# Second self attention: exponentials signalled in halves, projections between the two halves of the transposes

**Trace summary.** One profiled execution on the slowest core, in us unless ns is written; L12 is line 12 of the kernel. 1 busy time (PEld: TensorE's weight loads), 2 busy tenths in 40 slices (PEclk: granted clock), 3 DMA queues, 4 the chain that ended last, 5 costly groups with the idle time before them and its releaser, 6 DMA issues. The chain is left out here.

```text
span 2979.3 us, 95994 instructions
## 1 busy us (share of the span) xinstructions
PE 2584.0 (87%) x30306; PEld 2052.2 (69%) x30307; DVE 1857.3 (62%) x5306; ACT 1760.9 (59%) x6384; POOL 1398.7 (47%) x2914
## 2 busy tenths in 40 slices
PE   4999999799999999638777896999999799999995
PEld 4899898566666666427555775777777678888884
DVE  2666665566666666515322444777777658888886
ACT  2666666355555555201333664778787667888884
POOL 0333333233333333170466445676666536666665
PEclk7999999799999999868888997999999999999998
DMA  5222222211111111011222221111111111111100
GB/s 144 68 72 73 70 73 62 51 39 37 37 37 37 37 37 30 23 58 48 65 62 64 65 63 44 48 47 43 48 45 45 31 35 30 31 31 29 30 26 12
DMA packets 252209, 143.26 MB, mean 48 GB/s; under 512 B 33568, under 2 KB 246048, under 8 KB 252064
## 3 DMA queue, kind: packets, MB, share of 16 engines
q1 hardware_dynamic: 243360, 123.45, 14.9%
q0 software_dynamic: 8704, 17.97, 1.8%
HBM read 84.41 MB, written 48.51 MB: 45 GB/s over the span
## 5 line engine op out<-in xcount | busy, mean ns | idle before, releaser
L1649 ACT ACTIVATE pr<-psT 120x512 f32<-120x512 f32 (+1 forms) x512 | 277.9, 595 | 276.6 <-PE psT L1555 276.6
L1260 ACT ACTIVATE pr<-psS,small 128x128 f32<-128x128 f32 x1024 | 363.3, 380 | 125.3 <-DVE small L1331 102.0
L1694 DVE TENSOR_REDUCE small<-psS 128x4 f32<-128x992 f32 x256 | 303.2, 1185 | 91.2 <-PE psS L1559 91.2
L1545 PE MATMUL psT<-cross_Qm,cross_xf 32*120 32x512 f32 (+1 forms) x1024 | 305.6, 639 | 33.7 <-DVE cross_xoT L1742 30.4
L2199 POOL DMA_INDIRECT results<-experts_ob,experts_xb x144 | 137.8, 957 | 225.2 <-ACT experts_ob L2046 206.7
L1260 ACT ACTIVATION_READ_ACCUMULATOR pr<-psS,small 128x1 f32 x1024 | 223.3, 218 | 0.0
L2166 DVE SCALAR_TENSOR_TENSOR experts_bgh<-experts_bth,psS 128x256 f32<-128x256 f32 x144 | 60.6, 421 | 233.4 <-ACT experts_bth L2038 160.1
L1550 PE MATMUL psS<-cross_xf,cross_Qm 32*128 32x248 f32 x1024 | 193.1, 427 | 0.5 <-DVE small L1694 0.5
L1032 POOL TENSOR_SCALAR pr<-pr,small 128x120 f32<-128x120 f32 x512 | 179.1, 366 | 25.0 <-DVE small L985 25.0
L1331 DVE TENSOR_REDUCE small<-psS 128x8 f32<-128x1024 f32 x128 | 156.7, 1224 | 45.3 <-PE psS L1225 42.3
L1190 PE MATMUL psT<-ident,pr 128*128 128x128 f32 x1024 | 140.7, 281 | 48.0 <-ACT pr L1260 48.0
(11 more groups left out here) (344 smaller groups left out, 7902.7 us busy)
## 6 DMA issues: line engine op xcount, KB each, us to landing
self_parts<-results SPq DMA_DIRECT2D x64, 192.0 KB, 2.4
slots<-blank SPq DMA_DIRECT2D x18, 520.0 KB, 4.3
experts_xb<-slots SPq DMA_DIRECT2D x144, 65.0 KB
self_near<-in_x SPq DMA_DIRECT2D x128, 64.0 KB, 1.9
between<-self_xo SPq DMA_DIRECT2D x128, 64.0 KB, 1.6
cross_x<-between SPq DMA_DIRECT2D x128, 64.0 KB, 1.8
cross_res<-between SPq DMA_DIRECT2D x128, 64.0 KB, 1.8
cross_cx<-in_ctx SPq DMA_DIRECT2D x128, 60.0 KB, 1.8
```

The costliest lines, as they stand in the source:

```text
L1260: last = act.activation(pr[e.slot % 4][:, cols], K.S[e.slot % 2][:, cols], ACT.Exp, bias=nmax[e.slot % 4][:, n:n + 1], accum_out=tot[k.slo ...
L1545: pe.matmul(T[0:size, 512 * n:512 * n + 512], xf[t.slot][rows(g), every][:, places[ck]], Qm[t.slot][rows(g), :], start=True, stop=False)
L1649: act.activation(PT[k][0:sizes[ck], half], T[0:sizes[ck], half], ACT.Exp).then_inc(exped, 1)
L1694: dve.tensor_reduce(out, src, AX.X, ALU.max, negate=True).then_inc(maxed, 1)
```

**Starting point.**

| | us |
|---|---|
| median of three runs | 2987.14 (2982.65 to 2993.84) |
| the profiled execution's own time | 2981.14 |
| span of its profile | 2979.3 |
| TensorE busy (matmul) | 2584.0 (87%) |
| VectorE busy | 1857.3 (62%) |
| ScalarE busy | 1760.9 (59%) |
| GpSimd busy | 1398.7 (47%) |

**Task.**

```python
def _L1_attn_ref(x, w_qkv, w_out):
    qkv = x @ w_qkv
    q, k, v = jnp.split(qkv, 3, axis=-1)
    ...
    q = _apply_rope(q, cos, sin)
    k = _apply_rope(k, cos, sin)
    scores = jnp.einsum('bhqd,bhkd->bhqk', q, k) * scale
    scores = jnp.where(causal, scores, jnp.finfo(scores.dtype).min)
    attn = jax.nn.softmax(scores, axis=-1)
    out = jnp.einsum('bhqk,bhkd->bhqd', attn, v)
    out = out.transpose(0, 2, 1, 3).reshape(B, S, D)
    return out @ w_out
...
x = _layernorm(x + _L1_attn_ref(x, L1_attn_w_qkv, L1_attn_w_out), axis=-1)
```

**Change tried.** ScalarE now signals `exped` twice for each unit, behind the fourth and behind the eighth exponential, and every wait on `exped` counts two signals a unit. TensorE's eight transposes become two calls of `turn_half`: the first four wait for the first signal and stand where all eight stood, the other four wait for the second signal and stand behind the projections (of either step), ahead of the mask's matmuls. ScalarE's copy of the second half of the transposes moves from behind the second exponential of the next unit to behind the fourth.

```diff
+                def turn_half(t, half):
+                    if t.live:
+                        need(pe, exped, t.done(2, half + 1))
+                        need(pe, pT_sb[half], (t - 1).done())
+                        for n in range(4):
+                            last = pe.transpose(W[half][:, n * P:(n + 1) * P],
+                                                pr[t.slot % 4][:, (4 * half + n) * P:(4 * half + n + 1) * P], K.ident[:])
+                        last.then_inc(pT_ps, 1)
+
                 def step(u):
                     t, j, i = u - 2, u.slot % units, item(u)
                     b, a = i + 1, i + 2
-                    if t.live:
-                        need(pe, exped, t.done())
-                        for half in range(2):
-                            need(pe, pT_sb[half], (t - 1).done())
-                            for n in range(4 * half, 4 * half + 4):
-                                last = pe.transpose(W[half][:, (n % 4) * P:(n % 4 + 1) * P],
-                                                    pr[t.slot % 4][:, n * P:(n + 1) * P], K.ident[:])
-                            last.then_inc(pT_ps, 1)
+                    turn_half(t, 0)
                     if j == 0 and b.live:
...
                         last.then_inc(shared_ps, 1)
+                    turn_half(t, 1)
                     if u.live:
-                        need(pe, exped, (u - 2).done())
+                        need(pe, exped, (u - 2).done(2))
...
                     for n, (g, m) in enumerate(heads((u.slot - 1) % units)):
-                        if t.live and n == 2:
+                        if t.live and n == 4:
                             need(act, O_ps, (t - 2).done(J))
                             need(act, pT_ps, t.done(2))
                             act.copy(pT[t.slot % 2][:, 512:1024], W[1][:]).then_inc(pT_sb[1], 1)
...
-                    if e.live:
-                        last.then_inc(exped, 1)
+                            if n % 4 == 3:
+                                last.then_inc(exped, 1)
...
-                            need(dve, exped, t.done())
+                            need(dve, exped, t.done(2))
...
-                        need(dve, exped, (u - 4).done())
+                        need(dve, exped, (u - 4).done(2))
```

**Estimate beforehand.** The prediction took the order of TensorE's queue to set the time in the second self attention. Removing 64 waits of 0.74 us saves 47 us, less about 5: 42 off 2987, so 2945 us, between 2930 and 2972.

**Outcome.** Change in run time: -1.8%.

| | before | after |
|---|---|---|
| median, us | 2988.04 (2981.55 to 2993.84, 8 runs) | 2932.69 (2926.32 to 2936.26, 8 runs) |
| ratio to before, 95% interval | | 0.9817 (0.9803 to 0.9831) |
| span of the profile, us | 2979.3 | 2927.9 |
| first to last exponential of the stage, us | 549.5 (1821.0 to 2370.5) | 496.6 (1820.0 to 2316.6) |

The kernel is 55 us faster. In the two profiled executions the spans differ by 51.4 us and the stage of the second self attention by 52.9 us, so the gain lies in that stage.

A forecast was written before the change was run, and what follows sets the result against it.

The forecast's parts named there:

- four transposes could start early, and the projections would cover the rest: TensorE, second self attention: four transposes ready about 2 us earlier; projections, about 1.5 us, outlast the 0.74 us wait.
- the later copy on ScalarE leaves little room: ScalarE's copy ends at 2108.30, the product with V starts at 2108.43: 0.13 us left, so TensorE may wait a little.
- The fear that a late copy would trade one stop for another: Copy late by over 0.74 us: TensorE gets another wait of 0.8 us, kernel about 2991 us; chance of slower 0.04.
- The size of the sum: Second self attention: 64 times 0.74 is 47 us, less about 5 us, giving 42 us off 2987.
- the 5 us taken off: Deduction from the 47 us gain for the tight ScalarE copy and the added waits, about 5 us.
- the price of the stop: TensorE's wait for the first unit's eighth exponential before its transposes: 0.74 us in each of 64 sequences.
- The forecast's sequence without the stop: One sequence of the second self attention, 8.56 us, would take about 7.85 us without the 0.69 us idle.

**Why the prediction was right, and where its sum was too small.**

**The cause of the gain.** In the kernel before, TensorE worked through the second self attention without a pause but for one stop in each of 64 sequences: ahead of the first unit's transposes it waited for that unit's eighth exponential, 0.74 us in the mean. The change removes this stop. In the mean a sequence went from 8.63 to 7.82 us, the stage from 549.5 to 496.6 us, and the kernel from 2988.0 to 2932.7 us. That the wait was the cause is shown by putting it back alone: with the first four transposes waiting for the eighth exponential and all else as after, the kernel took 2987.1 us, 0.999 of the time before, with stops of 0.70 and 0.72 us in its trace.

**That four transposes could start early, and the projections would cover the rest: right, and both were needed.** The stop has to be filled with work that doesn't depend on the late exponentials. The fourth exponential starts 1.85 us ahead of the eighth (forecast: ready about 2 us earlier). The projections, forecast at about 1.5 us of work, take 0.89 us in the step that had the stop; with the four transposes ahead of them it is 1.39 us, which is still more than 0.74. With the early signal but the eight transposes together, ahead of the projections, the kernel took 2957.1 us: the four early transposes cover 0.44 us of the stop and the rest, 0.31 us or more, moves in front of the fifth. With all eight behind the projections no wait for an exponential was left on TensorE, yet the kernel took 2956.0 us: VectorE's copy of the first half came later, the rotary products queued behind it came later too, and TensorE was held 0.13 us at its product with V. With the rotary products put ahead of that copy this hold-up was gone and the kernel took 2944.7 us. So the projections alone cover the late exponentials, but the early half of the transposes also keeps VectorE's queue on time. The 12 us by which that last variant stays behind the kernel after are not settled; its sequence took 7.91 us against 7.80, which accounts for 0.11 x 64 = 7 of them.

**That the later copy on ScalarE leaves little room, priced with other new waits at 5 us: wrong, it cost under 1 us.** The copy ends 0.13 us before the product that needs it, as had been worked out, but TensorE is held there in only 12 of 102 units, by 0.05 us each; with the copy put back behind the second exponential the kernel took 2936.4 us, the same within the intervals. The fear that a late copy would trade one stop for another fell with it.

**The size of the sum: 42 us forecast, 55 measured.** The time, 2932.7 us, lies near the lower end of the range of 2930 to 2972. The mechanism was right and two terms were mis-sized. Of the 5 us taken off, at least 4 were not due. The other part was the price of the stop. It was read as the idle time in the wait's row, 0.74 us. The time from the product with V to the next transposes was 1.33 us with a recorded idle of 0.69 (2108.43 to 2109.76 before), and is 0.57 us without a stop (2102.40 to 2102.97 after), so the stop cost 0.76, not 0.69: when nothing follows, the last matmul's own end, 0.07 us, counts as busy time, and when work follows it is overlapped. Over 64 sequences that is 4 to 5 us. (The forecast's sequence without the stop, about 7.85 us, had the same flaw: 8.56 less 0.69 is 7.87, and 7.80 was measured.) Together, 64 x 0.81 = 52 us, which is also the difference of the mean sequences, 8.63 and 7.82 us. The stage became 52.9 us shorter, and about 1.7 of that belong to the clock, which in the profiled execution before stood at its lower level (1.2 GHz) in the stage's first microseconds. The 3 us between 52 and the 55 of the medians lie within the noise: the interval of the ratio allows 50 to 59 us. The windows tell the same of the price: in one sequence before, 7.87 of 8.56 us are recorded as busy, in one after, all 7.80, for the same matmuls. The Trainium skill (Perfetto Trace Analysis, Tensor Engine Instruction) says that a matmul's end in the trace is estimated and not observed; these numbers agree that busy time of TensorE is not a firm measure of its work.

**What bounds the stage now.** TensorE, in every window of 100 us between 1900 and 2300, has no recorded idle time. The other engines wait for it. The Trainium skill (Perfetto Trace Analysis, Optimizing Scalar/DVE Operations) advises that where ScalarE isn't saturated but leaves gaps on another engine, "breaking up instructions may allow work to be completed sooner". Here the instructions were already one for each head, and only the signal was broken up: by itself it gave 33 us of the 55 (0.989 of the time before).

**What to carry to other kernels.**

Where one engine runs in order and stops once in each round for the last piece of another engine's batch, split the signal, start what the first pieces allow, and put independent work of its own queue in front of the rest; the work that fills the gap must be at least as long as the stop (here four transposes alone, which covered 0.44 us, were too little for 0.74). When work changes place in a queue, follow what else stands in the consumers' queues: moving all the transposes back freed TensorE from one wait and gave it another, by way of a copy at the head of VectorE's queue. Price a stop by the distance between the starts of the work around it, with and without the stop, and not by the recorded idle time.

**What the runs showed of the hardware.**

The recorded idle of TensorE understates a stop: 0.69 us of idle cost 0.76 us, and in one sequence 7.87 us were recorded as busy with the stop and 7.80 us without it, for the same matmuls. A wait inside a run of eight transposes didn't show in the timeline as idle time ahead of the matmuls, but as a longer block, 1.40 us instead of 1.09; the weight loads showed it, as a wait of 0.34 us.
